# A fused Mamba and FP6 tower: TensorE's output projection at the head of its slot, where it stood at the slot's end

### What is the reference?

```python
h = embedding[x]
# selective scan on layernorm(h): d_inner 512, state 16, conv of 4 taps
xz = ln(h) @ W_in;  x_inner, z = split(xz)
x_conv = silu(conv_b + causal_conv(x_inner, conv_w))
delta, B, C = split(x_conv @ W_xproj);  delta = softplus(delta @ W_dt + b_dt)
for t in range(L):
    state = exp(delta[t] * A) * state + B[t] * x_conv[t]
    y[t] = sum(state * C[t], over the 16 states) + x_conv[t] * D
h = h + (y * silu(z)) @ W_out            # the output projection
h = h + mx_fp6(layernorm(h)) @ mx_fp6(W_ffn).T + bias
```

### Which lines change?

`project_out` is called first in TensorE's slot, ahead of `sum_state` and both `exponents`. It was called after both `exponents` and `project_ffn`, ahead of `turn_y(n, 0)`. The slot number (15 after the window's start), the waits inside the function and the other engines' programs stay as they are.

```diff
             for s in range(FIRST, LAST):
+                n = window_at(s, 15)
+                if n is not None:
+                    project_out(n)
                 if 0 <= s - 2 < SLOTS:
                     sum_state(s - 2)
                 if 0 <= s + 1 < SLOTS:
...
                 n = window_at(s, 22)
                 if n is not None:
                     project_ffn(n)
-                n = window_at(s, 15)
-                if n is not None:
-                    project_out(n)
                 n = window_at(s, 7)
                 if n is not None:
                     turn_y(n, 0)
```

### What does the profiler show before the change?

One profiled execution on the slowest core, in us unless ns is written; L12 is line 12 of the kernel. 1 busy time (PEld: TensorE's weight loads), 2 busy tenths in 40 slices (PEclk: granted clock), 3 DMA queues, 4 the chain that ended last, 5 costly groups with the idle time before them and its releaser, 6 DMA issues.

```text
span 2100.5 us, 28484 instructions
## 1 busy us (share of the span) xinstructions
PE 1626.7 (77%) x9380; PEld 822.4 (39%) x9380; DVE 1925.2 (92%) x2932; ACT 1505.6 (72%) x1894; POOL 576.1 (27%) x504
## 2 busy tenths in 40 slices
PE   5788778778877877778777878878778877777764
PEld 3433334443443443334443343444333444343322
DVE  4689999999999999999999999999999999999994
ACT  3777777777777777777777777768678777777650
POOL 4222223232323232223232223233123323132211
PEclk9878999899999899989999989989899999999866
DMA  4777667767766766766776776776777776776760
GB/s 124 180 182 188 172 171 189 184 168 190 187 176 179 187 173 175 186 175 177 187 177 171 186 178 172 188 180 180 178 182 181 186 178 171 176 187 176 184 168 15
DMA packets 109074, 365.76 MB, mean 174 GB/s; under 512 B 10011, under 2 KB 60394, under 8 KB 75776
## 3 DMA queue, kind: packets, MB, share of 16 engines
q1 hardware_dynamic: 105856, 361.84, 67.9%
q0 software_dynamic: 3072, 2.10, 0.6%
HBM read 306.88 MB, written 50.33 MB: 170 GB/s over the span
## 4 chain that ended last, share of the span: by engine, by line
DVE 46%; PE 29%; issue 11%; ACT 7%; DMA 4%; POOL 1%; DVEq 0%; SPq 0%; POOLq 0%; ACTq 0%
DVE g_ps L916 18%; DVE h L930 16%; PE pj L749 8%; PE pj L691 7%; DVE xc L875 6%; PE y_ps L632 5%; PE v_ps L607 5%; ACT dec L454 4%; DMA rt<-ln_rows 3%; DVE dl L885 2%; ACT dec L458 1%; DVE st L848 1%; DMA e<-in_emb,ids_sb 1%; DVE v L968 1%; PE pj L715 1%
## 5 line engine op out<-in xcount | busy, mean ns | idle before, releaser
L930 DVE SCALAR_TENSOR_TENSOR h<-xr,bs,g_ps 128x512 f32<-128x512 f32 x1024 | 720.1, 745 | 18.2
L454 ACT ACTIVATE dec<-v_ps 128x1024 f32<-128x1024 f32 x512 | 524.8, 1025 | 244.2 <-PE v_ps L607 244.1
L916 DVE TENSOR_TENSOR g_ps<-dec,h 128x1024 f32<-128x1024 f32 x512 | 659.1, 1287 | 27.0 <-ACT dec L458 5.1
L458 ACT ACTIVATE dec<-dec 128x1024 f32<-128x1024 f32 x512 | 540.3, 1055 | 0.0
L607 PE MATMUL v_ps<-rt,sel_v 72*128 72x512 bf16 x1024 | 341.8, 418 | 221.9 <-ACT dec L454 184.1
L632 PE MATMUL y_ps<-h,cw 128*32 128x512 f32 x2048 | 304.7, 669 | 201.9 <-DVE h L930 201.6
L607 PEld LDWEIGHTS v_ps<-rt,sel_v 72*128 72x128 bf16 x1024 | 65.5, 98 | 591.3 <-issue 488.6
L691 PE MATMUL pj<-w_eff,xc 128*128 128x512 f32 x512 | 240.4, 614 | 0.0
L383 POOL TENSOR_TENSOR dl<-dl,ln_parts 128x512 f32<-128x512 f32 x64 | 87.3, 1364 | 368.9 <-ACT dl L516 368.9
L875 DVE SCALAR_TENSOR_TENSOR xc<-xi,conv_w_sb,xc 128x256 f32<-128x256 f32 x384 | 187.0, 556 | 0.0
L376 POOL TENSOR_TENSOR ve<-mv,ln_eps 128x2 f32<-128x2 f32 x32 | 33.7, 1055 | 534.1 <-DVE mv L851 534.1
(11 more groups left out here) (101 smaller groups left out, 1939.1 us busy)
## 6 DMA issues: line engine op xcount, KB each, us to landing
xr<-x_rows SPq DMA_DIRECT2D x256, 1024.0 KB, 7.2
ln_rows<-ln_parts SPq DMA_DIRECT2D x64, 384.0 KB, 8.7
rt<-ln_rows SPq DMA_DIRECT2D x256, 96.0 KB
x_rows<-xr_sb SPq DMA_DIRECT2D x64, 256.0 KB, 7.4
xi<-xi SPq DMA_DIRECT2D x31, 384.0 KB, 9.4
out<-e SPq DMA_DIRECT2D x64, 128.0 KB
w_in_sb<-in_w_in SPq DMA_DIRECT2D x1, 1024.0 KB
xr<-in_w_xd_t SPq DMA_DIRECT2D x1, 1024.0 KB, 7.4
```

The lines of the kernel that those rows point to most:

```text
L454: act.activation(dec[:, p % DEC_RING, :, :], v_ps[:, :, :], ACT.Exp).then_inc(v_taken, 1)
L458: act.activation(dec[:, p % DEC_RING, :, :], dec[:, p % DEC_RING, :, :], ACT.Exp, scale=-1.0)\
L916: dve.tensor_tensor(g_ps[:, :, :], dec[:, p % DEC_RING, :, :], h[:, s % HALF, 2 * k:2 * k + 2, :], ALU.mult)\
L930: dve.scalar_tensor_tensor(out=h[:, hf, q, :], in0=xr[:, s % RING, q, :], scalar=bs[:, n % 2, step, q:q + 1], in1=g_ps[:, q % 2, :], op0=A ...
```

### How fast was the old version?

| | |
|---|---|
| median of 3 runs | 2106.74 us (2103.13 to 2111.23) |
| profiled execution: time, span | 2102.31 us, 2100.5 us |
| busy: VectorE, TensorE, ScalarE, GpSimd | 92%, 77%, 72%, 27% of the span |
| mean share of DMA queue q1 | 67.9% of 16 engines |
| granted TensorE clock, mean | 0.894 |
| chain of waits, by engine | DVE 46%, PE 29%, issue 11%, ACT 7%, DMA 4% |
| chain of waits, costliest lines | DVE L916 18%, DVE L930 16%, PE L749 8%, PE L691 7%, DVE L875 6% |

### Did it help?

Change in run time: -1.5%.

The changed kernel takes 2074.19 us (median of 6 runs, 2067.2 to 2087.52) against 2107.45 us before (6 runs): ratio 0.9854, 95% interval 0.982 to 0.9889, some 33 us less. The profiled execution has a span of 2072.3 us at a mean granted TensorE clock of 0.918, against 2100.5 us at 0.894.

The account below looks back on a forecast made before the run. VectorE, 92% busy, was taken to bound the kernel, held up by TensorE where the change acts. 36.9 us plus most of 13.4, less some 10, gave about 40 us saved: 2066 us, between 2048 and 2098 in 8 of 10 cases.

Parts of the forecast that it names:

- VectorE stands still for the projection, and the change ends that.: VectorE's wait for the output projection, 36.9 us over 31 windows, 1.2 us each, goes with the change.
- The projection runs in the idle stretch, and the gain comes of that.: At the slot's head the projection uses TensorE's 4.50 us hole, running about 1058.7 to 1063.9 instead of 1065.6 to 1070.8.
- TensorE's lead of 2.9 us removes most of the wait at the gate.: After the exponents TensorE is some 2.9 us ahead, which should remove most of VectorE's 13.4 us wait before the gate.
- The later state sum costs nothing.: State sum comes about 2.6 us later, ending near 1065.2; VectorE overwrites at 1069.00, so nearly 4 us to spare.
- Some 10 us turn up elsewhere.: Some 10 us subtracted from the saving for VectorE waits that turn up elsewhere once it runs earlier.
- measured 5.2 us: Matmuls of the output projection, 5.2 us, moved within TensorE's order with none removed.
- most of 13.4: Term of the saving: most of VectorE's 13.4 us wait for the state sum before the gate.

### Why was the prediction right in its time and wrong in part of its reason?

The forecast was 2066 us, in a range of 2048 to 2098: the output projection, moved to the head of its slot, would run while TensorE otherwise stands idle, and be done when VectorE asks for it. 2074.19 us was measured, 33 us less than before where 40 were forecast.

The main cause is TensorE's clock in the chain of work that leads from one idle stretch to VectorE's gate (L940, which multiplies the state sum by the SiLU of z). Before, once a window, TensorE idles, in most windows for 4.5 us; its granted clock falls from 1.00 to 0.50, and the two spreads of exponents and most of the output projection behind the idle stretch run at 1.2 GHz. VectorE then waits for that chain at two places, the addition of the projection's result (L945) and the gate, 50.3 us over the span. With the change it waits 23.4 us; the mean clock rises from 0.894 to 0.918, and the time at the low clock over the steady state falls from 315 to 229 us. That the clock alone is enough to take such waits away was shown: with the order of before, and small matmuls put into the idle stretch, the two waits were 21.8 us and the kernel took 2059.77 us (ratio 0.9816) at a clock of 0.927, though 20.3 of the 44.8 us of span that it saved are busy time of VectorE and not waits. The Trainium skill, "TensorE: Matmul & The Clock Gate", Part 1, says that the array's clock has these two levels and goes by how busy the engine has been recently; the trace agrees, with 1.00 ahead of the idle stretch and 0.50 behind it.

Point by point:

- *VectorE stands still for the projection, and the change ends that.* Right: 36.9 us became 3.5. But the step that took this wait for a loss of its own was wrong. With the wait at the addition taken away alone, and TensorE's order kept, the kernel took 2097.25 us (ratio 0.9971, interval to 1.0006), and the gate's wait grew from 13.4 to 55.7 us. The addition was only the first place where TensorE's lateness showed.
- *The projection runs in the idle stretch, and the gain comes of that.* The path was as forecast: counted from the start of ScalarE's SiLU of z, the projection ran from 0.7 to 6.1 us in the window read (forecast: 0.6 to 5.8), and the state sum behind it ended at 7.1 (forecast: 7.1). That the gain comes of it is the step that failed. With the projection behind the state sum, where it can't use the idle stretch, the kernel took 2073.8 us, the same as the change; TensorE was idle as long as before there, and its matmuls took 25.6 us less. And with small matmuls in the idle stretch, neither that place (2071.64 us) nor the head of the slot (2080.94 us) was faster than the old place (2059.77 us). Once the idle stretch is filled, the order brings nothing that these runs can measure; where it isn't, the new order comes with a higher clock.
- *TensorE's lead of 2.9 us removes most of the wait at the gate.* Wrong: 13.4 us rose to 19.9. (By the prediction's own rows the lead is 2.6 us: 5.2 moved away, less the 2.6 by which the state sum comes later.) The lead came, but doesn't last. Counted from ScalarE's SiLU, in the mean of 28 windows of the steady state, TensorE has the exponents and the projection behind it at 12.6 us before and 8.3 after, it starts the delta projection (`project_u`) at 16.6 and 14.2 and ends it at 20.2 and 18.9, and VectorE's gate starts at 21.8 and 20.6: of 4.3 us ahead 1.2 are left. TensorE's wait for loads of `rt`, the rows that the exponents are spread from, grew from 34.8 to 66.3 us, the clock falls in that idle time, and the delta projection behind it takes 682 ns per matmul instead of 614, in one window 5.29 us in place of 3.60.
- *The later state sum costs nothing.* Right: VectorE waited for it 1.1 us in all at the overwrite.
- *Some 10 us turn up elsewhere.* Right in size, if the gate is counted: it took 6.5 us more and VectorE's other idle time 4.2 us more.

The prediction counted the projection at its measured 5.2 us and took that for the work's own time. It was a time spent mostly at half the clock (0.69 in the mean of the 5.2 us): the same sixteen matmuls take 3.62 us at the full one. In the sum, the term "most of 13.4" failed: the gate gave nothing and took 6.5 us. The allowance for waits elsewhere happened to cover that, and VectorE's busy time fell by 5.5 us that nobody had counted. So the sum came out near the measurement partly by luck.

One thing stays open. In the change itself the earlier place (in the window read the projection starts 2.3 us ahead of the state that the sum waits for) and the higher clock act together, and part of the lead is paid back at the low clock. No run kept the clock as it was and moved the projection into the idle stretch, so the two are not separated in the change; that the clock is the main cause rests on the kernel that gained as much with the projection behind the state sum, out of the idle stretch, and on the one that gained as much with the order of before and the stretch filled. The latter gives a measure: there TensorE, again counted from ScalarE's SiLU, had the exponents and the projection behind it at 9.7 us and started the delta projection at 14.0, against 8.3 and 14.2 with the change. The 1.4 us that the change is further ahead are gone by then.

### What carries over to other kernels?

Ahead of moving a piece of TensorE's work, read the granted clock of the stretch that it runs in: a piece behind a long idle stretch may stand in the profile at half speed, and its duration is then no property of the work. A wait of the bounding engine for one result may be only the first sign of a late engine; look whether the bounding engine already waits at the next place for the same engine (0.21 us here, so nothing was to spare) before the first wait is counted as a gain. And an engine that runs earlier waits elsewhere, here for loads and for ScalarE, with idle time behind which its clock fell again (to 0.52 in the first 2.4 us of the delta projection).

### What did the runs show of the hardware that was not expected?

The clock fell not only behind the idle stretch of 4.5 us: in the changed kernel with eight small matmuls ahead of the projection it fell behind two waits of TensorE, of 1.75 and 1.21 us, that had 0.6 us of work between them, to 0.54 in the matmuls that followed.

Where VectorE's convolution or decay and GpSimd's split of the logarithm meet, one of the two engines takes longer, and which one differs. A window of the kernel before where VectorE does, and a window of the kernel after where GpSimd starts as the convolution ends and takes longer itself:

```profile
1051.16 3.72 DVE L875 SCALAR_TENSOR_TENSOR xc<-xi,conv_w_sb,xc 128x256 f32<-128x256 f32 x6
...
1052.51 1.35 POOL L383 TENSOR_TENSOR dl<-dl,ln_parts 128x512 f32<-128x512 f32 x1 [8.64 <-ACT dl L516]
...
1054.69 1.21 POOL L387 TENSOR_TENSOR ln_parts<-dl,ln_parts 128x512 bf16<-128x512 f32 x1
...
1054.81 2.18 DVE L916 TENSOR_TENSOR g_ps<-dec,h 128x1024 f32<-128x1024 f32 x1
```

```profile
1474.16 2.46 DVE L875 SCALAR_TENSOR_TENSOR xc<-xi,conv_w_sb,xc 128x256 f32<-128x256 f32 x6
...
1476.39 2.38 POOL L383 TENSOR_TENSOR dl<-dl,ln_parts 128x512 f32<-128x512 f32 x1 [9.52 <-ACT dl L516]
1476.53 1.23 DVE L916 TENSOR_TENSOR g_ps<-dec,h 128x1024 f32<-128x1024 f32 x1
```

Six convolution steps take 3.72 us or 2.46, a decay 2.18 or 1.23, and GpSimd's first subtraction (L383) 1.35 or 2.38. For VectorE that is 2.2 us between these two windows, in which GpSimd starts 1.35 and 2.23 us behind the convolution. The Trainium skill, "SBUF — State Buffer", section "Who interferes with whom", says that a VectorE instruction with two SBUF inputs contends with a GpSimd instruction that reads SBUF; both are such instructions here, and the trace agrees. With small matmuls in TensorE's idle stretch and the order of before, 16 of the 64 such sets of six steps took over 3 us, against 25 before, and VectorE's convolution fell from 187.0 to 176.7 us over the span.
